# Turned probabilities copied from buffer to buffer, and the score banks re-divided 3 : 1 : 1

### What is the reference?

```
scores = einsum('bhqd,bhkd->bhqk', xq_t, k_t) / sqrt(128)
attn   = softmax(scores + causal mask)
out    = einsum('bhqk,bhkd->bhqd', attn, v_t)      # then  out @ wo
x = x + layernorm(attention(layernorm(x)))
x = x + layernorm(quantised_product(layernorm(x)))
```

### Which lines change?

The turned probabilities no longer go through device memory. `save_turned` and `load_pT` become one step, `place_turned`: the same four DMAs per unit now write straight into the tile's columns of `pT`. So that their destination runs over the partitions in natural order, the key with which an element belongs changes place: key 4k + c of a block is now in row k, quarter c, where it was key 32c + k. Exp therefore reads its scores in order and writes consecutive elements into four different quarters. The wait on the place in `pT`, which was the load's, is now the first transfer's. ScalarE's first copy of a tile waits for its last three units instead of the load.

PSUM is divided anew: three slots of two banks for `P`, `S` and now also `N`, `X`, `G`, `H`; one bank for `W`; one bank for the value products. `INV_BUFS` is 2, as the number it replaces. All lists of `ORDERS` are written anew; of them the diff shows TensorE's, the body of VectorE's and the DMA queue's. The remaining edits rename `ps_r` to `ps_s` where `N`, `X`, `G` and `H` moved.

```
-SLOTS = 2
-RING = 2
-OUT_BANKS = 2
+SLOTS = 3
+RING = 1
+OUT_BANKS = 1
...
     ("TensorE", "first"): """
-        N0' N1' N2' N3' P0' N4' N5' P1' N6' N7' P2' U0' P3' P4' S0' S1' S2' S3' S4' S5' S6' S7' P5' U1' O0'
-        S8' S9' O1' O2' S10' O3' S11' O4'""",
+        N0' N1' N2' N3' N4' N5' P0' N6' P1' N7' P2' P3' S0' U0' S1' S2' S3' P4' S4' S5' O0' S6'""",
     ("TensorE", "body"): """
-        S12 W0 S13 S14 O5 O6 W1 S15 S16 O7 O8 O9 S17 S18 W2 O10 S19 O11 O12 S20 O13 S21 W3 O14 O15 S22 O16
-        O17 O18 S23 P0' O19 O20 O21 P1' O22 O23 O24 P2' O25 O26 O27 P3' O28 O29 O30 U0' O31 W4 S0' S1' O32
-        O33 S2' P4' W5 S3' S4' O34 S5' O35 S6' W6 S7' P5' W7 O0' O1' U1' S8' S9' S10' S11' O2' O3' O4'""",
+        S7 P5 O1 O2 U1 W0 O3 S8 S9 O4 S10 S11 O5 W1 O6 S12 S13 W2 S14 O7 O8 O9 S15 S16 S17 O10 O11 W3 O12
+        O13 O14 S18 S19 P0' O15 O16 S20 S21 O17 S22 O18 O19 O20 S23 P1' O21 W4 O22 O23 O24 P2' O25 O26 O27
+        P3' O28 S0' U0' O29 O30 O31 W5 S1' S2' O32 S3' P4' O33 O34 O35 W6 S4' S5' O0' W7 S6'""",
     ("TensorE", "last"): """
-        S12 S13 O5 W0 S14 S15 W1 O6 O7 S16 X0 S17 S18 S19 S20 S21 O8 O9 O10 O11 O12 X1 W2 O13 O14 O15 S22
...
+        P5 O1 S7 U1 O2 O3 S8 S9 S10 S11 W0 S12 O4 O5 W1 S13 S14 O6 O7 W2 S15 O8 O9 S16 X0 O10 O11 O12 O13
...
     ("VectorE", "body"): """
...
+        R1 S6 S7 C3 C4 P5 D6 R2 R3 O1 C5 D7 V1 S8 W0 S9 D8 D9 S10 S11 O2 W1 D10 D11 S12 W2 R4 S13 S14 D12
+        D13 O3 S15 S16 D14 D15 S17 R5 D16 D17 S18 S19 O4 D18 P0' R6 S20 D19 W3 S21 S22 D20 D21 O5 S23 P1'
+        D22 D23 R7 C0' W4 P2' C1' O6 C2' P3' V0' S0' S1' D0' W5 S2' S3' D1' R0' D2' D3' P4' O7 S4' W6 S5'
+        D4' O0' D5' W7""",
     ("DMA", "first"): """
-        K0' K1' x0' x1' x2' e0' K2' K3' x3' L0' c0' L1' m0' L2' D0' D1' D2' I0' D3' D4' n0' R0' I1' J0' R1'
-        D5' D6' R2' L3' D7' J1' I2' R3' J2' D8'""",
+        x0' K0' x1' K1' x2' x3' e0' K2' K3' L0' m0' c0' n0' D0' I0' D1' J0' D2' L1' D3' D4'""",
     ("DMA", "body"): """
-        D9 K0' D10 D11 K1' D12 D13 R4 I3 D14 D15 K2' J3 D16 R5 D17 I4 D18 D19 K3' J4 I5 R6 D20 D21 I6 J5 J6
-        L0' D22 D23 R7 D0' I7 I0' D1' J7 J0' D2' D3' D4' R0' L1' R1' D5' D6' I1' I2' R2' D7' J1' J2' L2' L3'
-        R3' D8'""",
+        L2 L3 I1 D5 J1 K0' K1' I2 I3 D6 D7 J2 K2' D8 D9 D10 D11 J3 K3' I4 D12 D13 D14 D15 D16 J4 I5 D17 D18
+        J5 D19 L0' D20 L1' I6 D21 J6 D22 D23 D0' I7 I0' J7 D1' J0' D2' D3' D4'""",
...
-            def save_turned(G, u):
+            def place_turned(G, u):
+
                 t, h0, heads = UNITS[u]
                 run = heads * (t + 1) * QUAD
-                held(pT_loaded[t % 2], 16 * upto(HALF_TILES, G - 1, t // 2 + 1))
+                if h0 == 0:
+                    s, ahead = tiles_over(t)
+                    held(pv_done, upto(NB, G + ahead, FIRST_BLOCK[s + 1]))
                 sp.wait_ge(prob_turned, NU * G + u + 1)
                 for a in range(QUADS):
                     src = prob_unit(u)[a * QUAD:(a + 1) * QUAD].rearrange("k (c x) -> k c x", c=QUADS)
-                    dst = turned[t].rearrange("(c k) a x -> a k c x", c=QUADS)[a]
-                    at = h0 * (t + 1) * QUAD
-                    sp.dma_start(dst[:, :, at:at + run], src).then_inc(turned_saved[u % PROB_BUFS], 16)
-
-            def load_pT(G, t):
...
-                dst = pT.bitcast(F32)[:, PT_AT[t] * QW:(PT_AT[t] + t + 1) * QW]
-                sp.dma_start(dst, turned[t].rearrange("p a x -> p (a x)")).then_inc(pT_loaded[t % 2], 16)
+                    at = PT_AT[t] * QW + (a * REP + h0) * (t + 1) * QUAD
+                    sp.dma_start(pT.bitcast(F32)[:, at:at + run], src).then_inc(turned_placed[u % PROB_BUFS], 16)
...
-                act.wait_ge(turned_saved[u % PROB_BUFS], SAVED * upto(TURNS, G, u // PROB_BUFS))
+                act.wait_ge(turned_placed[u % PROB_BUFS], SAVED * upto(TURNS, G, u // PROB_BUFS))
                 act.wait_ge(max_done, NU * G + u + 1)
-                to = prob_unit(u).rearrange("p (c h j k) -> p h j c k", c=QUADS, h=heads, k=QUAD)
+                to = prob_unit(u).rearrange("p (c h j k) -> p h j k c", c=QUADS, h=heads, k=QUAD)
...
-                    src = ps_s[:, s, at:at + (t + 1) * P].rearrange("p (j c k) -> p j c k", c=QUADS, k=QUAD)
+                    src = ps_s[:, s, at:at + (t + 1) * P].rearrange("p (j k c) -> p j k c", c=QUADS, k=QUAD)
...
                 if j == 0:
-                    act.wait_ge(pT_loaded[t % 2], 16 * upto(HALF_TILES, G, t // 2 + 1))
+                    for u in range(FIRST_UNIT[t], FIRST_UNIT[t + 1])[-PROB_BUFS:]:
+                        act.wait_ge(turned_placed[u % PROB_BUFS], SAVED * upto(TURNS, G, u // PROB_BUFS + 1))
```

More of the change, by code:

```diff
@@ L87 @@
-        S23 W3 X2 O16 O17 O18 O19 O20 X3 O21 O22 O23 W4 O24 G0 W5 H0 O25 O26 O27 G1 O28 W6 H1 G2 O29 O30 H2
-        O31 O32 O33 G3 H3 O34 O35 G4 W7 G5 H4 H5 G6 H6 G7 H7""",
+        P5 O1 S7 U1 O2 O3 S8 S9 S10 S11 W0 S12 O4 O5 W1 S13 S14 O6 O7 W2 S15 O8 O9 S16 X0 O10 O11 O12 O13
+        O14 S17 S18 S19 W3 X1 S20 S21 S22 O15 O16 O17 O18 S23 W4 O19 O20 X2 O21 O22 O23 O24 O25 X3 O26 O27
+        W5 G0 W6 O28 O29 G1 H0 H1 G2 O30 O31 O32 O33 O34 O35 G3 H2 W7 G4 H3 H4 G5 G6 H5 H6 G7 H7""",
     ("ScalarE", "first"): """
-        K0' K1' K2' N0' N1' K3' N2' N3' L0' L1' N4' N5' N6' N7' C0' U0' C1' V0' C2' S0' S1' S2' S3' C3' S4'
@@ L91 @@
-        S5' S6' S7' L2' C4' E0' U1' V1' E1' E2' C5' E3' O0' S8' S9' E4' L3'""",
+        K0' K1' N0' N1' K2' N2' K3' N3' N4' L0' N5' N6' C0' N7' U0' C1' C2' V0' S0' S1' S2' S3' C3' E0' S4'
+        S5' O0'""",
     ("ScalarE", "body"): """
-        S10 E5 E6 S11 S12 E7 O1 S13 S14 E8 E9 O2 K0' S15 S16 K1' E10 E11 S17 E12 E13 S18 K2' O3 S19 E14 E15
-        E16 S20 E17 E18 S21 K3' S22 O4 E19 E20 E21 S23 E22 E23 E24 E25 E26 C0' E27 E28 E29 E30 C1' E31 U0'
-        E32 C2' V0' E33 E34 O5 S0' S1' C3' S2' E35 O6 S3' S4' S5' S6' C4' E0' O7 S7' E1' U1' E2' L0' C5' L1'
@@ L96 @@
-        V1' O0' E3' E4' S8' S9' L2' L3'""",
+        L1 C4 E1 E2 S6 L2 L3 U1 S7 E3 E4 C5 V1 E5 K0' S8 O1 S9 E6 S10 E7 O2 E8 K1' S11 E9 K2' S12 S13 E10
+        E11 S14 E12 O3 E13 E14 S15 K3' S16 S17 S18 E15 E16 E17 E18 S19 E19 E20 S20 S21 O4 E21 S22 E22 E23
+        E24 S23 O5 E25 E26 E27 C0' U0' E28 C1' C2' E29 E30 E31 E32 E33 V0' S0' S1' O6 S2' E34 E35 S3' E0'
+        C3' O7 S4' S5' L0' O0'""",
     ("ScalarE", "last"): """
-        S10 S11 E5 E6 E7 E8 S12 S13 O1 S14 S15 S16 S17 S18 O2 S19 E9 X0 E10 b0 E11 E12 E13 b1 E14 S20 E15 X1
@@ L99 @@
-        E16 E17 O3 S21 E18 S22 S23 X2 O4 E19 E20 E21 E22 X3 E23 b2 b3 d0 E24 E25 E26 O5 d1 G0 b4 E27 E28 d2
-        E29 O6 E30 b5 E31 G1 f0 d3 G2 E32 E33 b6 d4 E34 G3 f1 E35 d5 O7 G4 d6 f2 b7 f3 G5 d7 G6 f4 f5 G7 f6
-        f7""",
+        L1 E1 C4 S6 E2 E3 E4 U1 L2 L3 V1 C5 S7 S8 S9 E5 O1 S10 E6 b0 E7 E8 S11 O2 E9 S12 S13 S14 E10 E11 E12
+        E13 E14 X0 O3 b1 b2 S15 S16 S17 S18 X1 E15 E16 S19 E17 E18 E19 O4 E20 S20 S21 E21 E22 E23 E24 E25 O5
+        S22 S23 E26 E27 b3 X2 d0 d1 O6 X3 E28 E29 E30 b4 G0 E31 E32 d2 b5 b6 G1 d3 E33 E34 G2 E35 d4 O7 f0
@@ L111 @@
+        D13 O3 S15 S16 D14 D15 S17 R5 D16 D17 S18 S19 O4 D18 P0' R6 S20 D19 W3 S21 S22 D20 D21 O5 S23 P1'
+        D22 D23 R7 C0' W4 P2' C1' O6 C2' P3' V0' S0' S1' D0' W5 S2' S3' D1' R0' D2' D3' P4' O7 S4' W6 S5'
+        D4' O0' D5' W7""",
     ("VectorE", "last"): """
-        S11 O1 D10 S12 R4 D11 S13 Z0 D12 D13 S14 Y0 S15 W0 W1 D14 S16 O2 D15 D16 S17 R5 a0 S18 a1 S19 D17
-        D18 Y1 D19 X0 S20 S21 O3 Y2 D20 X1 S22 O4 S23 R6 W2 c0 a2 c1 W3 R7 a3 Y3 D21 D22 D23 X2 X3 O5 d0 W4
-        c2 a4 c3 d1 W5 c4 O6 a5 e0 d2 c5 W6 a6 e1 d3 e2 c6 d4 e3 O7 d5 W7 a7 d6 e4 c7 e5 d7 e6 e7""",
+        R1 R2 S6 C3 C4 D6 P5 S7 O1 C5 V1 S8 D7 S9 S10 D8 D9 S11 R3 W0 a0 S12 O2 D10 Z0 c0 W1 a1 D11 S13 S14
@@ L182, in plan @@
 def plan():
-    ring_uses = sum(kind in "NW" for kind, n, _ in STAGES["TensorE", "first"])
-    slot_uses = sum(kind in "PS" for kind, n, _ in STAGES["TensorE", "first"])
+    ring_uses = sum(kind == "W" for kind, n, _ in STAGES["TensorE", "first"])
+    slot_uses = sum(kind in "NPS" for kind, n, _ in STAGES["TensorE", "first"])
     ring = [None] * (RING + -ring_uses % RING)
```

82 lines of the change are left out of this document (35 added, 47 removed).

### What does the profiler show before the change?

One profiled execution on the slowest core, in us unless ns is written; L12 is line 12 of the kernel. 1 busy time (PEld: TensorE's weight loads), 2 busy tenths in 40 slices (PEclk: granted clock), 3 DMA queues, 4 the chain that ended last, 5 costly groups with the idle time before them and its releaser, 6 DMA issues.

```text
span 1112.3 us, 17003 instructions
## 1 busy us (share of the span) xinstructions
PE 981.0 (88%) x4528; PEld 766.3 (69%) x4528; DVE 810.1 (73%) x1022; ACT 532.7 (48%) x1053; POOL 737.5 (66%) x574
## 2 busy tenths in 40 slices
PE   3978899899999999889998999999999999775874
PEld 3757587777877777768776787767776777553653
DVE  5877567775687568766786568657785768899986
ACT  2245534565455634653466445553465345343332
POOL 5417685677757684777667784778477766285865
PEclk9989999999999999999999999999999999886887
DMA  6047961888268944896288826795389717754301
GB/s 193 10 117 220 277 211 51 242 236 246 80 192 240 278 134 116 235 263 236 45 240 247 242 80 183 230 280 152 86 249 264 250 38 232 234 177 126 116 14 57
DMA packets 161738, 198.03 MB, mean 178 GB/s; under 512 B 34608, under 2 KB 133168, under 8 KB 156592
## 3 DMA queue, kind: packets, MB, share of 16 engines
q1 hardware_dynamic: 161712, 197.73, 61.1%
HBM read 119.93 MB, written 77.73 MB: 178 GB/s over the span
## 4 chain that ended last, share of the span: by engine, by line
POOL 43%; issue 34%; DVE 11%; PE 7%; DMA 2%; ACT 1%; POOLq 1%; SPq 1%; DVEq 0%; ACTq 0%
POOL pT L877 24%; POOL rope_a L872 7%; POOL wqkv_lo L861 5%; POOL oT_lo L882 4%; PE ps_s L591 3%; POOL wo_lo L865 2%; PE ps_r L648 1%; DVE rounded L1069 1%; DVE neg_max L1025 1%; DVE prob L1029 1%; PE ps_s L616 1%; DVE stats L950 1%; DMA turned<-prob 1%; DMA stage<-in_L_attn_wv_dram 1%; DMA pT<-turned 1%
## 5 line engine op out<-in xcount | busy, mean ns | idle before, releaser
L877 POOL TENSOR_TENSOR pT<-pT,pT_hi 128x512 fp32r<-128x512 f32 x288 | 394.8, 1389 | 146.3 <-ACT pT_hi L779 146.0
L779 ACT CAST pT_hi<-pT 128x512 fp32r<-128x512 f32 x288 | 170.0, 617 | 227.8 <-DMA pT<-turned 150.6
L1029 DVE STREAM_TRANSPOSE prob<-prob 128x768 f32<-128x768 f32 (+4 forms) x192 | 183.4, 966 | 103.7 <-ACT prob L770 102.3
L770 ACT ACTIVATE prob<-ps_s,neg_max 128x128 f32<-128x128 f32 (+7 forms) x256 | 188.5, 739 | 145.6 <-DVE neg_max L1025 101.8
L1025 DVE TENSOR_REDUCE neg_max<-ps_s 128x2 f32<-128x256 f32 (+5 forms) x192 | 179.8, 946 | 84.3 <-PE ps_s L620 84.0
L616 PE MATMUL ps_s<-kT_hi,qT_hi 128*128 128x512 f32 (+3 forms) x384 | 150.6, 392 | 54.3 <-ACT prob L770 37.5
L872 POOL TENSOR_TENSOR rope_a<-rope_a,rope_b 128x1024 f32<-128x1024 f32 (+1 forms) x48 | 101.4, 2113 | 75.4 <-DVE rope_b L1002 75.4
L882 POOL TENSOR_TENSOR oT_lo<-o_sb,oT_hi 128x512 fp32r<-128x512 f32 x64 | 82.9, 1296 | 93.5 <-ACT oT_hi L785 93.5
L633 PE MATMUL ps_o<-pT_hi,v_hi 128*128 128x512 f32 x288 | 126.1, 438 | 18.7 <-POOL pT L877 18.6
L618 PE MATMUL ps_s<-kT_hi,qT_lo 128*128 128x512 f32 (+3 forms) x384 | 135.7, 353 | 0.0
L617 PE MATMUL ps_s<-kT_lo,qT_hi 128*128 128x512 f32 (+3 forms) x384 | 135.6, 353 | 0.0
(11 more groups left out here) (95 smaller groups left out, 1611.5 us busy)
## 6 DMA issues: line engine op xcount, KB each, us to landing
turned<-prob SPq DMA_DIRECT2D x192, 128.0 KB, 2.9
turned<-prob SPq DMA_DIRECT2D x192, 96.0 KB, 2.5
inv_b<-inverses SPq DMA_DIRECT2D x64, 256.0 KB, 4.0
pT<-turned SPq DMA_DIRECT2D x8, 2048.0 KB, 8.0
turned<-prob SPq DMA_DIRECT2D x128, 112.0 KB, 4.7
pT<-turned SPq DMA_DIRECT2D x8, 1792.0 KB, 8.5
pT<-turned SPq DMA_DIRECT2D x8, 1536.0 KB, 8.0
turned<-prob SPq DMA_DIRECT2D x128, 80.0 KB, 2.6
```

The costliest lines, as they stand in the source:

```text
L770: nc.scalar.activation(to[:, i], src, ACT.Exp, bias=neg_max[:, c:c + 1], accum_out=row_sum[:, c:c + 1]).then_inc(exp_done, 1)
L779: nc.scalar.copy(by_quad(pT_hi[:, b % HI_BUFS, :]), pT_block(b).bitcast(F32)).then_inc(pT_hi_done, 1)
L877: nc.gpsimd.tensor_tensor(block, block.bitcast(F32), by_quad(pT_hi[:, b % HI_BUFS, :]).bitcast(F32), ALU.subtract).then_inc(pT_lo_done, 1)
L1029: nc.vector.transpose(prob_unit(u), prob_unit(u)).then_inc(prob_turned, 1)
```

### How fast was the old version?

| | |
|---|---|
| median of 3 runs | 1112.27 us (1108.77 to 1113.13) |
| profiled execution | 1114.06 us, of which the span from first to last instruction is 1112.3 us |
| TensorE busy (matmul) | 981.0 us, 88% of the span, 4528 matmuls |
| VectorE, GpSimd, ScalarE busy | 810.1 us (73%), 737.5 us (66%), 532.7 us (48%) |
| DMA | 197.73 MB on SyncE's queue, 161,712 packets |
| mean granted clock of TensorE | 0.961 |

### What was predicted before the run?

TensorE was taken to bound the loop, idle only 6.1 us a turn. Terms −25 − 4 − 7 − 2 + 3.5 = −34.5 us brought the span from 1112.3 to 1077.8, giving a forecast of 1078 us, range 1038 to 1122.

### Did it help?

The kernel now needs 2.4% less time.

The changed kernel takes 1083.47 us (median of 4 runs, 1081.05 to 1084.87); the kernel before, on the same chip, 1110.52 (4 runs, 1107.72 to 1113.13). The ratio is 0.9755, with an interval of 0.9721 to 0.9788: faster by 27 us. The profiled execution of the changed kernel took 1084.87 us, its span is 1083.1 us.

What follows compares the result with a forecast made beforehand.

Steps and rivals of the forecast that it cites:

- Bytes: DMA queue: the whole-tile loads go, 75.5 of 197.73 MB; share falls from 61.1% to 38% at equal byte cost.
- A unit's transfer: Direct DMAs into `pT`: four per unit stay, landing taken as 2.9 us, with 8.0 us as the other end.
- Third pair: Score banks in the loop: one more pair removes most of TensorE's waits for Exp, −25 of 33.4 us.
- Values waiting for GpSimd: TensorE's waits in the loop for GpSimd's low half of a block: −4 of 7.6 us, as copies start without the load.
- One bank for values: Tile changes in the loop: first value block waits for VectorE's scaling of the tile before, mostly covered; +3.5 us.
- The hold: A tile's first transfer waits for old values in its `pT` columns: covered, 0; as slower rival 1143.5 us, chance 0.13.
- their rival: The banks give it back: five us a turn lost at the eight tile changes cancel the gain, 1112 us; chance 0.09.
- Start: Chain of waits at 79 to 89 us: one load of 7.01 us goes, −7 us.
- End: Tail after the loop: VectorE's quantisation stays the limit, only its idle time can be had; −2 us.
- Exp writes apart: ScalarE's Exp writing consecutive elements far apart: price taken as 0, upper end 0.79 ns an element.
- the second rival: Exp pays for its strided writes: 10.5 us a group, a fifth reaching TensorE, 16 us, giving 1094 us; chance 0.15.
- More going: Rival: all the loop's bubbles go, 55 us, plus 12.7 at the start and 2.4 at the end, 1042 us; chance 0.15.

Runs made afterwards that it cites:

- runs of 32: The changed kernel with Exp writing in runs of 32 again and the value rows reordered by ScalarE's copy of the projected values: 1081.53 us.
- the moves: The changed kernel with one unit of scores and one projected pair of scores a few steps later in TensorE's list: 1089.7 us.
- the early inverse: The changed kernel with the loads of the inverse of tiles 2, 3 and 4 earlier on SyncE's queue: 1082.88 us.
- the swap: The changed kernel with tile 2's last value block before unit 11's scores on TensorE, and its scaling before that unit's maximum on VectorE: 1081.28 us.

### Why was the prediction right, and where it was not?

The forecast was 1078 us (1038 to 1122), the measurement 1083.47: the likeliest case came, and TensorE's waits for Exp went as forecast. Some of its steps were wrong, and part of the agreement is luck. Step by step:

**What bounds it** held: TensorE's busy share rose from 94.9% to 96.6%, and nothing else became the limit. Its busy time per turn, which was not to grow, fell from 114.9 to 113.0 us, and its shown idle time from 6.2 to 3.9. So nearly half of the 4.2 us came out of time that the profile shows as busy; the overlap at a wait and a clock below 1.00 lie in it.

**Bytes.** 122.23 MB, as forecast. The share came to 43.9%, not 38%, so "if a byte costs the same between buffers" did not hold. In the traces' packets, the loads that went (73.4 MB in packets of 4 KB and more) took 226.5 us of all 16 engines, 3.1 us per MB. The units' packets, 640 to 1024 bytes and 69.2 MB in both kernels, took 236 us towards device memory and take 282 us between buffers, 3.4 and 4.1 us per MB. So the bytes that went were somewhat cheaper than the mean of 3.4, and those that stayed became dearer. Part of that is not the destination: with the new lists through device memory the same packets take 259 us.

**A unit's transfer.** Landing was taken at 2.9 us for 128 KB, and is 2.7.

**Third pair.** Taken at −25 of 33.4 us. With 0.2 us added to each wait, 4.8 + 13 × 0.2 = 7.4 us are left: −26.

**Values waiting for GpSimd.** Taken at −4; 1.9 + 7 × 0.2 = 3.3 of 7.6 us are left: −4.3.

**One bank for values.** This term was mis-sized: 3.5 us were charged, and it is 13.4 + 13 × 0.2 = 16.0. The cover was counted on TensorE and VectorE, step for step; that the scaling needs an inverse which comes through SyncE's queue was left out, and the inverse was late (above). The prediction had added up the queue's issues (53.5 us of a turn, no limit) without placing the inverse among them: twenty issues ahead of it are 13.6 us. The hold has no part in it. A sign stood in the earlier trace rows: VectorE waited 13.1 us for the inverse already before, where a second bank for values hid it. The banks did give something back, then, though through another cause than their rival named.

**Projected operands** were costed at 0. Before, the waits for them were 5.2 us in 6, 1.5 in 6 and 1.2 in 1 in this stretch, 10.5 with 0.2 each; they are gone. A wait of 6.1 us in 6 for `wo_lo` has come, 7.3.

**The loop's sum.** Forecast −25.5, measured over six turns −25.1. That it agrees to half a microsecond is luck: the sum hides misses that offset each other, 12.5 us more for the value bank, some 3 less for the operands, and what the waits don't show. Per turn (780 us hold 6.44 turns of 121.1 and 6.67 of 116.9), the listed waits fall from (33.4 + 7.6 + 10.5)/6.44 = 8.0 to (16.0 + 7.3 + 7.4 + 3.3 + 0.5)/6.67 = 5.2 us, 2.8 of the 4.2. The granted clock was 0.99 in three of the five windows before, and 1.00 in all five after, some 0.7 us of a turn. The last 0.6 is not accounted for.

**Start.** Taken at −7, for the load that goes; the profiled execution shows −0.5. The load did go. What came in its place is seen in the windows of the changed kernel (the granted clock is the third number from the end)

```profile
45.00:60.00 15.00, 11.49 (x51) 9.66 (x51) 9.22 (x14) 4.14 (x14) 9.37 (x4) 0.66 0.00 1
...
45.00:165.00 120.00, 107.68 (x470) 84.77 (x470) 83.31 (x95) 70.80 (x116) 76.56 (x50) 0.91 0.47 119
```

and in that of the kernel before:

```profile
45.00:165.00 120.00, 103.01 (x462) 80.46 (x461) 78.57 (x91) 55.08 (x114) 70.35 (x48) 0.96 0.67 191
```

Both kernels have a stretch at TensorE's lower level, 1.2 of its 2.4 GHz, after its first idle time behind the projections: in the changed one it idles 1.80 us for a low half of the keys before 48.89 us, and the clock of the window is 0.66; in the kernel before it idles 4.24 us before 59.92, and the clock is 0.78 from 60 to 75 us. Both have shorter ones behind it: the kernel before shows 0.71 from 85 to 90 us, the changed one 0.71 from 70 to 75, 0.66 from 90 to 95 and 0.77 from 115 to 120. Over the 120 us the mean is 0.91 instead of 0.96. That is 0.05 of 120, 6 us where TensorE sets the pace, an estimate; the start fell short by 6.5. The profiles of the kernels with one edit (runs of 32, the moves, the early inverse, the swap) show 0.94 to 0.96 there, and a first turn of 111.8 to 114.0 us instead of 117.25. With their shift of the first rotation the gain there is 2.2 to 7.7 us (the 7.7 is that of the moves, whose profiled execution took 1082.52 us and the other six 1088.53 to 1091.37). So the step failed in the profiled execution, and more time at the lower level is the difference that the windows show; how much of the 7 us the median holds stays open.

**End.** Taken at −2, measured −3.6. VectorE is busy 28.77 us of 30 in the window of the earlier trace rows, but in the last 125 us of the span 101.4 us instead of 106.8; what sets the length of the end now was not measured.

**Exp writes apart.** This step failed. The price was put at 0, from ScalarE's row for strided reads; it is (2136 − 1115)/1024 = 1.0 ns an element, above the upper end of 0.79 that VectorE's row gave. ScalarE's row was for a step of two floats, while these writes lie four floats or more apart; VectorE's row, for a step of four, was the nearer one. The Trainium skill's rule on 16-byte lines (SBUF — State Buffer, Specifications), which spoke against this part, agrees with ScalarE's writes as measured here: each far write falls into another line than the one before it. By its own sign (near 1.9 us, now 2.1) the second rival was in, but the time did not follow: at 1.0 ns that rival would put TensorE's loss above 16 us, and taking the price away gained 2 us, within the noise. In the kernel before the same writes cost 56 us. Two pairs instead of three are one difference between the two kernels, the loads and the lists are others, and no run separates them.

**The hold** did not stall Exp: in the loop ScalarE waits 6.2 us in all for `pT<-prob` to free a buffer (16.7 over the span), and TensorE's wait for Exp is 7.4 us, so the landing of 2.7 us kept the chain inside its cover. The holds that there are in the loop (30.6 us in 14 waits from 120 to 900 us) come at tiles 0 and 1, not at 4 and 5, where the cover was counted as tightest.

**More going** did not come: the bubbles went from 6.1 to 4.05 us in 120, not to nothing, as the late inverse and `wo_lo` took part of them.

### What carries over to other kernels?

Count the cover of a step on every queue that it needs something from: the scaling was safe on the two engines that were counted, and late through the DMA queue, which issues one transfer after another (twenty in 13.6 us here). That a queue is no limit over a turn says nothing of what stands ahead of one small load. A price of latency is worth what the buffers in front of it leave uncovered, so the same microsecond in Exp was nearly free in the changed kernel and cost 56 us in the kernel before. Where several things are about equally late, undoing one can show nothing; put the small edits together before giving one up, and read the turns, as the whole time also holds the dips of the clock at the start.

### What did the hardware show that had not been expected?

ScalarE's writes of single floats far apart take 1.0 ns an element more than writes in runs of 32: 2136 instead of 1115 ns for 1024 columns of Exp, 1091 instead of 587 ns for a copy of 512 at a step of 16 bytes. And DMA bytes differ in price: 3.1 us per MB (of all 16 engines' time) for the whole-tile loads, 3.4 for the units' packets of 640 to 1024 bytes towards device memory, 4.1 for the same packets between buffers. A packet of 1024 bytes takes 68 ns between buffers on average instead of 51, while the median is 46 in both: some packets take far longer, and the rest do not change.
